# An edge list put in order by indirect transfers in place of products on TensorE

### What does this kernel compute?

```python
# N, D, R = 1250, 1024, 8; 21250 edges with src, dst, edge_type
def _rgcn(x, edge_index, edge_type, weight, root, bias):
    src, dst = (edge_index[0], edge_index[1])
    msgs = x[src]
    out = x @ root + bias
    for r in range(weight.shape[0]):
        mask = (edge_type == r).astype(x.dtype)
        sums = jax.ops.segment_sum(msgs * mask[:, None], dst, num_segments=n)
        cnt = jax.ops.segment_sum(mask, dst, num_segments=n)
        mean = sums / jnp.maximum(cnt, 1.0)[:, None]
        out = out + mean @ weight[r]
    return out
...
z = jnp.concatenate([u, x], axis=1) @ w_gate + b_gate
h = jnp.tanh(u) * z + x * (1.0 - z)
...
x = x + _L0_gnn_ref(_layernorm(x, axis=-1), edge_index, edge_type_8, ...)
x = x + _L0_ffn_ref(_layernorm(x, axis=-1)[None], ...)[0]   # 8 experts, top 2
```

### Which lines change?

The entry columns (row of Y, target within its block plus one, key of the weight) are worked out by VectorE as soon as the places are known. GpSimd clears a list in DRAM, writes 167 columns of 128 entries to their places with indirect transfers, four in flight, and reads the list back into SBUF. The one-hot products for row and target go, with the one-hots on VectorE and their scaling on ScalarE; the counting products stay. The transfers of the weight sums, and the store of the inverse counts, move from GpSimd's queue to ScalarE's. The columns lie where the sums of the quarters of x are put later, so VectorE waits for the list to be back before it makes those.

```diff
-        edge_row = keep.put("edge_row", [P, ET], I32)
-        edge_dst = keep.put("edge_dst", [P, ET], F32)
-        edge_key = keep.put("edge_key", [P, ET], I32)
+        edges = keep.put("edges", [P, ET, 3], I32)
         edge_w = keep.put("edge_w", [P, ET], F32)
...
+        SORTED = dram("SORTED", (P * (ET + 1), 3), I32)
...
-        place_lo = z2.put("place_lo", [P, ECOLS], F32)
-        place_hi = z2.put("place_hi", [P, ECOLS], F32)
-        val_src = z2.put("val_src", [P, ECOLS], F32)
-        val_dst = z2.put("val_dst", [P, ECOLS], F32)
+        place_at = z2.put("place_at", [P, ECOLS], I32)
+        entry = z2.put("entry", [P, ECOLS, 3], I32)
...
+        LF = 4
+        t_moved, list_moved, list_back, w_gathered = xin[6:6 + TS], pool_moved[:LF], pool_moved[LF], pool_moved[:2]
+        inv_stored = xin[6 + TS]
+        SCOLS = EFULL + (EREST > 0)
+        LISTED = [len(range(i, SCOLS, LF)) for i in range(LF)]
+        pool_moves = [n + (ET // 2 if i < 2 else 0) for i, n in enumerate(LISTED)] + [2, 0]
         T_STEPS = 8 * (R - R0)
...
                 def relation(r, first=False, last=False):
-                    if 1 <= r <= SORT_R:
-                        values(r, 0)
+                    if r == 1:
+                        act.wait_ge(places_ready, 1)
+                        t_load(0)
+                        t_load(1)
+                    elif 1 < r <= SORT_R:
+                        t_turn((r - 1) * SG1)
                     for h in range(2):
                         beside_x = first and h == 0
                         after = FIRST_SPLITS if beside_x else (0, 2, 4, 6)
...
                                 split_hi(*((r, 1) if h == 0 else (r + 1, 0)), after.index(j), first and h == 0)
                             if 1 <= r <= SORT_R:
                                 for part in range(1, SG1):
-                                    if value_time(part) == h * NT + j + 1:
-                                        values(r, part)
-
-                def value_time(part):
+                                    if t_time(part) == h * NT + j + 1:
+                                        t_turn((r - 1) * SG1 + part)
+                            if last and h == 0 and j < 9:
+                                t_turn(SORT_R * SG1 + j)
+                            if last and h == 0 and j == 1:
+                                act.wait_ge(inv_ready, 1)
+                                act.dma_start(INV.rearrange("(a b) c -> a (b c)", b=BT), inv[:]).then_inc(inv_stored, 16)
+
...
-                def values(r, part):
-                    g = (r - 1) * SG1 + part
-                    act.wait_ge(hot_ready, g + 1)
-                    for i in range(CPQ):
-                        c = g * CPQ + i
-                        hot = oh_val[:, i, 0].bitcast(F32)
-                        nc.scalar.activation(oh_val[:, i, 1], hot, ACT.Copy, scale=val_dst[:, c:c + 1])
-                        ins = nc.scalar.activation(oh_val[:, i, 0], hot, ACT.Copy, scale=val_src[:, c:c + 1])
...
+                def t_load(m):
+                    if m >= TS:
+                        act.wait_ge(t_moved[m % TS], 16 + 64 * (m // TS))
+                    s, k, part = m // 8, m // 2 % KH, m % 2
+                    for a in range(2):
+                        rows_of = weight[R0 + s][a * HALF + k * P:a * HALF + (k + 1) * P, :]
+                        act.dma_start(t_set[:, m % TS, a], rows_of.rearrange("p (b n) -> p b n", b=2)
+                                      [:, :, part * TQ:(part + 1) * TQ]).then_inc(t_moved[m % TS], 16)
+
+                def t_store(m):
+                    s, k, part = m // 8, m // 2 % KH, m % 2
+                    act.wait_ge(t_made, 4 * m + 4)
+                    for a in range(2):
+                        at = s * D + a * HALF + k * P
+                        act.dma_start(TW[at:at + P, :].rearrange("p (b n) -> p b n", b=2)
+                                      [:, :, part * TQ:(part + 1) * TQ], t_set[:, m % TS, a]).then_inc(t_moved[m % TS], 16)
+
+                def t_turn(m):
+                    t_store(m - 1)
+                    if m + 1 < T_STEPS:
+                        t_load(m + 1)
 
...
-                    equal(oh_val[:, :, 0], ET, place_hi).then_inc(hot_ready, 1)
-                    equal(oh_lo[:], P, place_lo)
                     equal(oh_khi[:], BT, key_hi)
                     equal(oh_klo[:], P, key_lo).then_inc(cols_ready, 1)
...
+                    v.tensor_copy(key_lo[:], edge_tmp[:])
+                    step(v.tensor_scalar(entry[:, :, 1].bitcast(F32), dlo[:], 1.0, None, ALU.add))
                     step(v.scalar_tensor_tensor(key_hi[:], blk[:], float(R), typ[:], ALU.mult, ALU.add))
+                    v.scalar_tensor_tensor(entry[:, :, 2], dlo[:], float(BT), key_hi[:], ALU.mult, ALU.add)
+                    step(v.scalar_tensor_tensor(entry[:, :, 0], typ[:], float(NP), fval[:, 0], ALU.mult, ALU.add))
 
...
-                    step(v.tensor_scalar(posf[:], blk[:], 0.0, float(1 << 16), ALU.is_lt, ALU.mult))
+                    step(v.tensor_scalar(posf[:], lanes[:].to_broadcast([P, ECOLS]), float(P * ET), None, ALU.add))
+                    step(v.scalar_tensor_tensor(posf[:], blk[:], 0.0, posf[:], ALU.is_lt, ALU.mult))
+                    step(v.tensor_scalar(tile_at[:, 0], iota[:, 0:ET], float(P), None, ALU.mult))
+                    step(v.memset(tile_at[:, 1], 0.0))
+                    for j in range(1, NT):
+                        step(v.scalar_tensor_tensor(tile_at[:, 1], tile_at[:, 0], blk_base[:, j:j + 1], tile_at[:, 1],
+                                                    ALU.is_ge, ALU.add))
+                    step(v.tensor_copy(tile_block[:], tile_at[:, 1]))
...
-                    step(v.tensor_copy(place_lo[:], dst_i[:]))
+                    step(v.tensor_copy(dlo[:], dst_i[:]))
                     step(v.tensor_scalar(dst_i[:], edge_tmp[:], 7, None, ALU.arith_shift_right))
-                    step(v.tensor_copy(place_hi[:], dst_i[:]))
+                    step(v.tensor_copy(fval[:, 1], dst_i[:]))
+                    step(v.scalar_tensor_tensor(fval[:, 0], dlo[:], float(ET), fval[:, 1], ALU.mult, ALU.add))
+                    step(v.tensor_scalar(dlo[:], blk[:], 0.0, None, ALU.is_lt))
+                    step(v.scalar_tensor_tensor(posf[:], posf[:], 1.0, dlo[:], ALU.mult, ALU.mult))
+                    step(v.tensor_tensor(fval[:, 1], fval[:, 0], dlo[:], ALU.mult))
+                    step(v.tensor_tensor(fval[:, 0], fval[:, 0], fval[:, 1], ALU.subtract))
+                    v.tensor_tensor(place_at[:], fval[:, 0], posf[:], ALU.add).then_inc(places_ready, 1)
 
...
-                step(v.tensor_copy(placed[:], PLACE_BANK[:, 0:2 * ET].rearrange("p (a t) -> p a t", a=2)))
                 step(v.tensor_scalar(inv[:], COUNT_BANK[:, 0:BT], 1.0, None, ALU.max))
                 v.reciprocal(inv[:], inv[:]).then_inc(inv_ready, 1)
-                step(v.tensor_copy(placed_i[:, 0], placed[:, 1]))
-                step(v.tensor_scalar(placed_i[:, 1], placed_i[:, 0], 3, None, ALU.arith_shift_right))
-                step(v.tensor_copy(edge_dst[:], placed_i[:, 1]))
-                step(v.tensor_scalar(placed_i[:, 2], placed_i[:, 0], R - 1, None, ALU.bitwise_and))
-                step(v.tensor_copy(tfl[:, 0], placed_i[:, 2]))
-                step(v.scalar_tensor_tensor(edge_row[:], tfl[:, 0], float(NP), placed[:, 0], ALU.mult, ALU.add))
-
-                step(v.tensor_scalar(tfl[:, 1], iota[:, 0:ET], float(P), None, ALU.mult))
-                step(v.memset(tfl[:, 2], 0.0))
-                for j in range(1, NT):
-                    step(v.scalar_tensor_tensor(tfl[:, 2], tfl[:, 1], blk_base[:, j:j + 1], tfl[:, 2],
-                                                ALU.is_ge, ALU.add))
-                step(v.tensor_copy(tile_block[:], tfl[:, 2]))
-                step(v.scalar_tensor_tensor(tfl[:, 3], tfl[:, 2], float(R), tfl[:, 0], ALU.mult, ALU.add))
-                step(v.scalar_tensor_tensor(tfl[:, 1], edge_dst[:], float(BT), tfl[:, 3], ALU.mult, ALU.add))
-                v.tensor_scalar(edge_key[:], tfl[:, 1], -float(BT), 0.0, ALU.add, ALU.max).then_inc(key_ready, 1)
-
...
-                dve.wait_ge(inv_out, 16)
+                dve.wait_ge(inv_stored, 32)
+                dve.wait_ge(list_back, 32)
                 step(both(s4sum, a21h, a21l, ALU.add))
...
-                pool.wait_ge(hot_ready, 1)
-                t_load(0)
-                t_load(1)
-                for m in range(T_STEPS):
-                    if m == SORT_R * SG1:
-                        pool.wait_ge(inv_ready, 1)
-                        pool.dma_start(INV.rearrange("(a b) c -> a (b c)", b=BT), inv[:]).then_inc(inv_out, 16)
-                    t_store(m)
-                    if m + 2 < T_STEPS:
-                        t_load(m + 2)
-                pool.wait_ge(inv_out, 16)
-                pool.wait_ge(key_ready, 1)
+                pool.wait_ge(places_ready, 1)
```

(83 more changed lines are left out.)

### What did one profiled run look like?

One profiled execution on the slowest core, in us unless ns is written; L12 is line 12 of the kernel. 1 busy time (PEld: TensorE's weight loads), 2 busy tenths in 40 slices (PEclk: granted clock), 3 DMA queues, 4 the chain that ended last, 5 costly groups with the idle time before them and its releaser, 6 DMA issues. The chain is left out here.

```text
span 1784.1 us, 22190 instructions
## 1 busy us (share of the span) xinstructions
PE 1701.7 (95%) x7896; PEld 1407.2 (79%) x7896; DVE 1098.0 (62%) x1484; ACT 727.1 (41%) x1231; POOL 766.3 (43%) x662
## 2 busy tenths in 40 slices
PE   7999999999999999999999999999889978999996
PEld 5888888888888888888877887878678866787885
DVE  8554666564564243334489999999889887434300
ACT  2315566541331312122166665665521213454453
POOL 1002222215765555601256656555355423555532
PEclk9999999999999999999999999999989977999998
DMA  5336655557234434343598888888745446786753
GB/s 209 95 113 209 189 169 171 176 156 254 84 99 126 141 118 149 113 144 129 186 352 307 299 290 294 282 270 299 265 169 171 166 141 214 191 234 171 179 106 59
DMA packets 140715, 333.94 MB, mean 187 GB/s; under 512 B 19234, under 2 KB 35666, under 8 KB 140608
## 3 DMA queue, kind: packets, MB, share of 16 engines
q0 software_dynamic: 50816, 159.29, 29.4%
q1 hardware_dynamic: 89792, 173.23, 29.0%
HBM read 236.07 MB, written 96.39 MB: 186 GB/s over the span
## 5 line engine op out<-in xcount | busy, mean ns | idle before, releaser
L1402 POOL DMA_INDIRECT gathered<-Y,edge_row x184 | 231.5, 1258 | 183.9 <-PE banks L1571 142.4
L835 ACT ACTIVATE ghi<-gathered,edge_w 128x1024 fp32r<-128x1024 f32 x184 | 211.0, 1151 | 141.6 <-DMA gathered<-Y,edge_row 87.6
L1378 POOL DMA_INDIRECT edge_w<-INV,edge_key x184 | 208.6, 1133 | 119.1 <-DMA edge_w<-INV,edge_key 96.7
L1429 PE MATMUL banks<-whi,xhi 128*128 128x512 f32 x640 | 252.7, 395 | 0.6 <-DVE xlo L1024 0.6
L1201 DVE SCALAR_TENSOR_TENSOR glo<-gathered,edge_w,ghi 128x1024 fp32r<-128x1024 f32 x184 | 235.7, 1281 | 26.4 <-ACT ghi L835 26.0
L1431 PE MATMUL banks<-whi,xlo 128*128 128x512 f32 x640 | 249.8, 390 | 0.0
L1430 PE MATMUL banks<-wlo,xhi 128*128 128x512 f32 x640 | 249.7, 390 | 0.0
L1570 PE MATMUL banks<-ghi,sel 128*128 128x512 f32 x368 | 146.2, 397 | 11.9 <-DVE glo L1201 11.7
L785 ACT ACTIVATE ring_hi<-raw_chunk 128x512 fp32r<-128x512 f32 x112 | 66.5, 624 | 207.5 <-PE banks L1533 152.3
L1571 PE MATMUL banks<-glo,sel 128*128 128x512 f32 x368 | 144.3, 392 | 0.0
L1429 PEld LDWEIGHTS banks<-whi,xhi 128*128 128x128 f32 x640 | 120.6, 188 | 25.3 <-DVE xlo L1024 1.2
(11 more groups left out here) (338 smaller groups left out, 3690.2 us busy)
## 6 DMA issues: line engine op xcount, KB each, us to landing
raw<-in_L_ffn_w SPq DMA_DIRECT2D x24, 1024.0 KB, 10.0
Y<-y_out SPq DMA_DIRECT2D x80, 256.0 KB, 3.3
t_set<-in_L_gnn_weight POOLq DMA_DIRECT2D x64, 256.0 KB, 4.8
TW<-t_set POOLq DMA_DIRECT2D x64, 256.0 KB, 3.8
raw_chunk<-TW SPq DMA_DIRECT2D x64, 256.0 KB, 2.8
w_stage<-in_L_gnn_weight SPq DMA_DIRECT2D x30, 512.0 KB, 5.1
raw_chunk<-in_L_gnn_weight SPq DMA_DIRECT2D x48, 256.0 KB, 2.9
Y<-half_v SPq DMA_DIRECT2D x40, 256.0 KB, 2.2
```

What stands on the lines that cost most here:

```text
L835: nc.scalar.activation(ghi[:, t % HR], gath[t % GR][:], ACT.Copy, scale=edge_w[:, t:t + 1]).then_inc(g_hi, 1)
L1378: nc.gpsimd.indirect_dma_start(out=edge_w[:, t:t + 1], out_offset=None, in_=INV, in_offset=bass.IndirectOffsetOnAxis(ap=edge_key[:, t:t + ...
L1402: nc.gpsimd.indirect_dma_start(out=gath[t % GR][:], out_offset=None, in_=Y, in_offset=bass.IndirectOffsetOnAxis(ap=edge_row[:, t:t + 1], a ...
L1429: pe.matmul(psum[slot][:], xhi[:, k, at], whi[h][:, k], start=(k == 0), stop=False)
```

### How long did it take before?

| | |
|---|---|
| median of 3 runs | 1781.91 us |
| the profiled execution | 1785.86 us, its span 1784.1 us |
| TensorE (PE) busy | 1701.7 us, 95% of the span |
| VectorE (DVE) / ScalarE (ACT) / GpSimd (POOL) busy | 1098.0 / 727.1 / 766.3 us |
| PE busy in 132 to 390 us of the span, granted clock | 258.00 of 258.00 us, 1.00 |
| PE busy in 490 to 850 us, granted clock | 360.00 of 360.00 us, 1.00 |
| the final scatter result<-ye, to landing | 7.8 us (median of 27) |
| the weight gather edge_w<-INV, to landing | 2.8 us (median of 184) |

### What did the forecast say?

The prediction took TensorE to bound relations 1 and 2 and later stages too. From 1781.9 us it took off 28.1 us (24 x 1.17) for the removed placing products, giving 1753.8 us, predicted as 1754 us, range 1749 to 1764.

### Faster or slower?

Run time went down by 1.6%.

The changed kernel takes 1752.70 us, the median of four runs (1751.88 to 1754.17), beside 1781.78 us (1780.7 to 1783.59) for the kernel before in the same comparison: ratio 0.9842, 95% interval 0.983 to 0.9854. That is 29.1 us less; in a second comparison (1753.08 beside 1780.49 us) it is 27.4 us less.

What follows compares the result with a forecast made beforehand.

Steps and rivals of the forecast that it cites:

- seven placing products: TensorE, relations 1 and 2: removing these from each of 24 parts saves 1.17 us a part, 28.1 us of the path.
- The list is off the path: GpSimd's list, four transfers in flight: 1.2 to 1.5 us a column, back near 325 to 380 us, in time.
- The weight gather starts sooner: The later weight gather, after the list: claimed to start sooner, not later; no size given for the shift.
- about 30 us of slack: Behind the start of VectorE's sums of x quarters: about 30 us of delay allowed before the kernel gets slower.
- The other side: GpSimd's list at 3.84 us a column: back near 770 us, kernel about 2070 us; chance of slower 0.10.
- beside the path: Weight sums' transfers moved to ScalarE's queue: claimed to lie beside TensorE in relations 1 and 2, with no cost counted.
- the first sum of quarters: VectorE's sums of x quarters: start claimed to move from 439.2 us to about 411 us.

### Why was the prediction right?

It said 1754 us, from 1781.9 less 28.1; the kernel took 1752.7 us, 29.1 us less than before (27.4 us in the second comparison).

**The main cause.** In relations 1 and 2 TensorE had no idle time, so 24 groups of seven placing products, 1.17 us a group, stood on the path, 28.1 us in all. The trace shows 27.6 us at the start of the next stage (499.1 to 471.5 us). With products of the same shape put back, used by nobody, the changed kernel took 1782.4 us, a ratio of 1.0006 (0.9997 to 1.0016) to the kernel before: the products were the whole price, and all else, VectorE's and ScalarE's lighter load included (37 and 109 us less busy in the 258 us up to the end of the sort), bought nothing when taken together.

**The size was read from starts.** In the kernel before, a placing product lasts 0.33 us (the 330 ns in this line, busy us and mean ns), which by 168 would make 55 us:

```profile
L1443 PE MATMUL banks<-oh_val,oh_lo 128*128 128x368 f32 x168 | 32.0, 330 | 0.0
```

Start to start it is 0.167 us, as neighbours overlap, and that is what the prediction took. The Trainium skill, page "TensorE: Matmul & The Clock Gate", section "Wait — 56ns, not 53.3ns?", gives the columns divided by 2.4 GHz plus about 2.5 ns for the distance of matmuls at the full clock. By that 368 columns would make an estimated 0.156 us and the seven 1.09 us; the trace has 1.17 us, slightly more, and 0.036 us for a counting product of 80 columns, which agrees. The counting products were then priced the same way from starts, 8.6 us, and leaving them out brought the next stage 8.7 us forward, where their durations of 0.2 us each would have made 33 us.

**The list is off the path, with room.** The estimate was 1.2 to 1.5 us a column and a list back at 325 to 380 us; it is 1.446 us and 367.5 us. What needs it, VectorE's sums of quarters of x, starts at 417.4 us, and waits then for another transfer. The weight gather starts sooner, as was said, at 381.3 in place of 437.0 us. Three lists that were made late (225 transfers in place of 167, two in flight, every column twice) were back at 446, 458 and 585 us and lost 8.6, 23 and 147 us, so each microsecond counts from about 437 us: the room is some 70 us. The prediction gave TensorE about 30 us of slack behind the start of the sums; by these runs it is some 20 us.

**Two in flight would not have done.** With two list transfers in flight in place of four, GpSimd waited 129.2 us for landings in place of 20.3, a column took 2.0 us, and the kernel took 1776.3 us, about 23 us of the gain given back; three were not tried. The Trainium skill, page "DMA: Bandwidth & Descriptors", section "Anatomy of one DMA — SWDGE (gpsimd) path", says that a transfer's fixed cost of about 2 us is mostly the wait for the landing to be confirmed, not its setup. The traces agree for these rows of 12 bytes in that the landing can be overlapped (2.88 us from the last issue's end to its landing, 20.3 us of waits in all with four in flight); but of the 1.446 us a column 1.06 us are GpSimd's own time and 0.27 us a gap without a wait, which stay with four in flight.

**The other side did not come.** The strongest account against the change had a slow list, priced at 3.84 us a column, the pace of the last stage's scatter, which adds rows of 4 KB with two in flight. Rows of 12 bytes cost 1.446 us with four in flight and 2.0 us with two; no run tells whether the rest lies in the size of the rows or in the adding.

**What the prediction passed over.** It called the transfers of the weight sums, moved to ScalarE, beside the path. In the changed kernel that held, as ScalarE's scalings of the one-hots are gone there. Moved alone, with the placing kept and ahead of those scalings, they made the kernel before 8.2 us slower (1789.6 us, TensorE waiting 6.0 us for scaled one-hots); behind the scalings they cost nothing (1782.2 us, ratio 0.9998). It also missed the 0.52 us that VectorE spends on clearing the list's buffer ahead of the one-hots of the target blocks: TensorE waits 0.7 us there, and with the clearing moved to GpSimd the next stage starts 0.5 us sooner. That half microsecond is what separates 28.1 us from the 27.6 us of the trace. And the first sum of quarters starts at 417.4, not 411 us, mostly because the last weight sum is stored later from ScalarE's turns (issued at 411.9 us; before, at 435.3, which less 27.6 is 407.7); TensorE was not yet waiting for these sums. The 27.6 us of the trace and the 29.1 and 27.4 us of the medians differ by no more than the spread of single runs, which is 2 to 3 us.

### What carries over to other kernels?

Where an engine has no idle time, what leaves it is worth the distance from start to start, not the sum of durations, and dummy work of the same shape put back shows at once whether anything else took part. Work that moves from the bound engine to slow transfers is free up to a room that can be measured by making it late in steps; here some 70 us were left with four transfers in flight and none with two. When transfers move to another engine's queue, look at what that engine does next for the bound one: here the same four transfers a part cost 8 us ahead of the work that TensorE needed and nothing behind it.

### What was not expected of the hardware?

A stall of TensorE cost more than its own length. After a wait of 3.6 us (225 list transfers) the wide products ran 0.43 us apart, the lower of the two clock levels (1.2 GHz; the granted clock was 0.72 over the 6 us from the first of them), before they were 0.227 us apart again at 2.4 GHz. After a wait of 15.9 us (two list transfers in flight) the granted clock was 0.63 in the 20 us with the stall and 0.94 in the next 20 us, and the stage that follows started 18.9 us later (490.4 in place of 471.5 us).

One indirect transfer of 128 rows of 12 bytes took GpSimd 0.97 us at the median and 1.06 us in the mean, in the changed kernel up to 1.77 us, and another 0.30 us passed before the next even where nothing was waited for. So about 1.27 us from start to start was the fastest seen, with two in flight as with four.
